# Gates ahead of values, signs made in the MLP, masked products ahead of the state's, and ScalarE's squares of x2 moved

## What was changed

The list of TensorE's work and those around it are put in another order, in three places.

- Start: the first gate projection goes ahead of the second turn of x, and the first value projection ahead of the third. The signs' operations on ScalarE and VectorE and their two turns on TensorE leave this stage and are done between the steps of the MLP, in other banks. VectorE copies the values of two chunks instead of three, ScalarE those of two instead of one.
- Attention: all masked products of a half are issued together, and the state's products of a chunk follow after both halves (`carried`). ScalarE's squares of x2 go behind the scores' copies and the root for o, into the next chunk's round. The turn of n for chunk 0 moves from the round of c = 2 to that of c = 3, the one for chunk 1 from the round of c = 3 to behind it.
- Banks: the turned n takes bank 1 for chunks 0 and 1, and bank 0 for the others.

```diff
         def g_ps(c):
...
-        sign1_ps, bin2_ps = bank(2), bank(3)
         def vz_ps(c):
...
         decay_ps = banks[:, 0:SC, 0:TB * P + 1]
-        wo_ps, nT_ps, qk_ps, ssq_ps, o_ps = bank(1), bank(0), bank(2), bank(2), bank(3)
+        wo_ps, qk_ps, ssq_ps, o_ps = bank(1), bank(2), bank(2), bank(3)
         def k_bank(c):
...
+        def nT_ps(c):
+            return bank(1 if c < SC else 0)
         def kT_ps(c):
...
         yT_ps = bank(1)
+        sign1_ps, bin2_ps = bank(1), bank(0)
         hid_ps = [bank(0), bank(4), bank(5)]
         def ffn_ps(c, t):
...
             def project_qk(c):
...
                     pe.wait_ge(S["w_qk_ok"], 1)
-                    pe.wait_ge(S["sign1T_ok"], 1)
+                    pe.wait_ge(S["gs_ok"], NC - 1)
                 else:
...
             def turn_k(c):
...
                 if c == 0:
-                    pe.wait_ge(S["bin2T_ok"], 1)
+                    pe.wait_ge(S["gs_ok"], NC)
                 elif c == 1:
                     pe.wait_ge(S["dec_ok"], NC)
-                elif c >= 3:
-                    pe.wait_ge(S["nT_ok"], c - 2)
                 for s in range(SC):
...
                 if c == 0:
-                    pe.wait_ge(S["v_ok"], NC - 1)
-                    pe.wait_ge(S["v_act"], 1)
+                    pe.wait_ge(S["v_ok"], NC - 2)
+                    pe.wait_ge(S["v_act"], 2)
                     pe.wait_ge(S["zb_ok"], NC)
...
-            def outputs(c, t):
-                if t % TB == 0:
-                    pe.wait_ge(S["attd_ok"], HALVES * c + t // TB + 1)
-                    pe.wait_ge(S["attp_ok"], HALVES * c + t // TB + 1)
-                if t == 0 and c == 0:
+            def outputs(c, a):
+                pe.wait_ge(S["attd_ok"], HALVES * c + a + 1)
+                pe.wait_ge(S["attp_ok"], HALVES * c + a + 1)
+                if a == 0 and c == 0:
                     pe.wait_ge(S["state_ok"], 1)
-                if t == 0 and c >= 1:
+                if a == 0 and c >= 1:
                     pe.wait_ge(S["osq_ok"], c)
                     pe.wait_ge(S["ogs_ok"], c)
-                if t % TB == 1:
-                    pe.wait_ge(S["state_ok"], c + 1)
-                for h in range(H):
-                    rows = slice(h * E, (h + 1) * E)
-                    ins = pe.matmul(o_ps[rows, cols(t)], v[:, c * TC + t, rows], att[:, c % 2, h, cols(t)],
-                                    start=True, stop=(t % TB == 0), skip_group_check=True)
-                if t % TB == 1:
-                    ins = pe.matmul(o_ps[:, cols(t)], state[:, c % 2, t // TB, :], qk[:, c, cols(t)],
+                for t in range(a * TB, (a + 1) * TB):
+                    for h in range(H):
+                        rows = slice(h * E, (h + 1) * E)
+                        pe.matmul(o_ps[rows, cols(t)], v[:, c * TC + t, rows], att[:, c % 2, h, cols(t)],
+                                  start=(t == 0), stop=(t % TB == 0), skip_group_check=True)
+            def carried(c):
+                pe.wait_ge(S["state_ok"], c + 1)
+                for s in range(SC):
+                    t = s * TB + 1
+                    ins = pe.matmul(o_ps[:, cols(t)], state[:, c % 2, s, :], qk[:, c, cols(t)],
                                     start=False, stop=True, skip_group_check=True)
-                if t == TC - 1:
-                    ins.then_inc(S["o_pe"], 1)
+                ins.then_inc(S["o_pe"], 1)
             def sum_squares(c):
...
                     pe.wait_ge(S["x2_ok"], c)
+                if c >= 2:
+                    pe.wait_ge(S["nT_ok"], c - 1)
                 pe.wait_ge(S["og_ok"], c + 1)
...
             def turn_n(c):
                 pe.wait_ge(S["n_ok"], c + 1)
-                if c < NC - 1:
-                    pe.wait_ge(S["state_ok"], min(c + 3, NC))
+                if c < SC:
+                    pe.wait_ge(S["x2_ok"], c + 2)
+                else:
+                    pe.wait_ge(S["state_ok"], NC)
                 if c >= 1:
...
                 for t in range(TC):
-                    ins = pe.transpose(nT_ps[:, cols(t)], n_sb[:, c % 2, t, :], ident[:, :])
+                    ins = pe.transpose(nT_ps(c)[:, cols(t)], n_sb[:, c % 2, t, :], ident[:, :])
                 ins.then_inc(S["nT_pe"], 1)
             def turn_sign1():
                 pe.wait_ge(S["sign1_ok"], 1)
-                pe.wait_ge(S["gs_ok"], NC - 1)
+                pe.wait_ge(S["x2_ok"], NC)
                 for j in range(NF):
...
             def turn_bin2():
                 pe.wait_ge(S["bin2_ok"], 1)
-                pe.wait_ge(S["gs_ok"], NC)
+                pe.wait_ge(S["nT_ok"], NC)
                 for j in range(NF):
...
             def turn_y(c):
...
                 if c == 0:
-                    pe.wait_ge(S["x2_ok"], NC)
+                    pe.wait_ge(S["sign1T_ok"], 1)
                 else:
...
                 if n == 0:
-                    pe.wait_ge(S["nT_ok"], NC)
+                    pe.wait_ge(S["bin2T_ok"], 1)
                     pe.wait_ge(S["sign1T_ok"], 1)
...
             keep_busy(2)
+            project_g(0)
             turn_x(1)
-            project_g(0)
+            project_vz(0)
             turn_x(2)
-            project_vz(0)
             project_g(1)
...
             project_vz(2)
-            turn_bin2()
             project_vz(3)
-            turn_sign1()
             decay(0)
...
                     project_qk(2)
+                if c == NC - 1:
+                    turn_n(0)
                 outputs(c, 0)
-                outputs(c, 1)
                 if c == 0:
...
                     project_qk(3)
-                outputs(c, 2)
-                outputs(c, 3)
-                if c >= 2:
-                    turn_n(c - 2)
+                outputs(c, 1)
+                carried(c)
                 if c >= 1:
...
                 sum_squares(c)
+            turn_n(1)
             up(0)
...
                 down(n - 2)
+                if n == 2 * NI - 1:
+                    turn_sign1()
                 if n == 2 * NI:
...
                     turn_y(0)
+                if n == 3 * NI:
+                    turn_bin2()
                 if n == 3 * NI + 1:
...
             def copy_nT(c):
                 act.wait_ge(S["nT_pe"], c + 1)
-                act.activation(nT[:, c, :], nT_ps, ACT.Copy).then_inc(S["nT_ok"], 1)
+                act.activation(nT[:, c, :], nT_ps(c), ACT.Copy).then_inc(S["nT_ok"], 1)
             def silu(n):
...
-            def signs():
+            def make_sign1():
                 act.wait_ge(w12_in, 32)
                 act.activation(sign1[:, :, :], w1_in[:, :, :], ACT.Sign).then_inc(S["sign1_ok"], 1)
+            def make_sign2():
                 act.activation(sign2[:, :], w2_in[:, :], ACT.Sign).then_inc(S["sign2_ok"], 1)
             def copy_sign1T():
...
             copy_xT(0)
+            silu_g(0)
             copy_xT(1)
-            silu_g(0)
-            signs()
             copy_xT(2)
+            copy_xT(3)
             silu_g(1)
-            copy_xT(3)
             silu_g(2)
...
             soft_z(1)
-            copy_bin2T()
-            copy_sign1T()
+            copy_v(NC - 2)
             decays(0)
+            copy_v(NC - 1)
             soft_z(2)
-            copy_v(NC - 1)
             decays(1)
...
                     decays(3)
-                if c >= 2:
-                    root_x2(c - 2)
                 if c >= 1:
                     root_o(c - 1)
+                if c >= 2:
+                    squares_x2(c - 2)
+                    root_x2(c - 2)
+                if c == NC - 1:
+                    copy_nT(0)
                 square_o(c)
-                if c >= 2:
-                    copy_nT(c - 2)
                 if c < NC - 1:
                     copy_k(c + 1)
-                if c >= 1:
-                    squares_x2(c - 1)
+            squares_x2(NC - 2)
             root_x2(NC - 2)
             root_o(NC - 1)
+            copy_nT(1)
             nc.scalar.preload_act_table_set("silu_and_others")
...
                 silu(n)
+                if n == NI:
+                    make_sign1()
                 if n == 2 * NI - 2:
                     copy_nT(NC - 1)
+                if n == 2 * NI - 1:
+                    copy_sign1T()
+                    make_sign2()
+                if n == 3 * NI:
+                    copy_bin2T()
                 if n == 2 * NI + 1:
...
                               None, ALU.mult).then_inc(S["w_qk_ok"], 1)
-            magnitude2()
-            scale_sign2()
             z_start(1)
             copy_v(1)
+            z_end(0)
             z_start(2)
-            copy_v(2)
-            z_end(0)
+            z_end(1)
             z_start(3)
-            z_end(1)
             scale_qk(0)
...
                     moments1(n // NI - 1)
+                if n == NI:
+                    magnitude2()
+                if n == 2 * NI:
+                    scale_sign2()
                 if n == 2 * NI + 1:
```

## What the kernel has to compute

```python
def block(x):                                # x: (8, 256, 128)
    h = rms(x, attn_norm_w)
    q, k, v = h @ Wq, h @ Wk, h @ Wv         # 4 heads, 16 wide for q and k, 32 for v
    glog = log_sigmoid(h @ Wgk1 @ Wgk2 + bgk2) / 16
    o = gla_chunk(q, k, v, glog)             # causal, with a carried state
    g = h @ Wg
    o = rms(o, gnorm_w) * (g * sigmoid(g))
    x2 = o @ Wo + x
    n = rms(x2, mlp_norm_w)
    return x2 + (silu(n @ W_gate) * (n @ W_up)) @ W_down      # inner width 352

def ffn(x):
    h = gelu(x @ (alpha1 * sign(w1)).T + b1)                  # alpha: row mean of |w|
    return h @ (alpha2 * sign(w2)).T + b2

x = layernorm(x + block(x))
x = layernorm(x + ffn(x))
```

## Baseline

| | |
|---|---|
| time, median of 3 | 117.6 us (117.57 to 118.34) |
| the profiled execution | 117.64 us, span 115.8 us |
| TensorE (PE) busy | 106.9 us, 92% |
| VectorE (DVE) busy | 77.5 us, 67% |
| ScalarE (ACT) busy | 62.0 us, 54% |
| GpSimd (POOL) busy | 40.1 us, 35% |
| granted TensorE clock, mean | 0.99 |
| TensorE on the chain that ended last | 77% |

### Profiler output for the unedited kernel

The page is one execution under the profiler, slowest core; times in us unless marked ns, Lnnn a source line. Parts: engine busy times, 40 slices in busy tenths (PEclk is TensorE's granted clock), DMA queues, the critical chain, the costliest instruction groups (busy, mean ns, idle before and its releaser), DMA issues.

```text
span 115.8 us, 2343 instructions
## 1 busy us (share of the span) xinstructions
PE 106.9 (92%) x811; PEld 79.6 (69%) x811; DVE 77.5 (67%) x272; ACT 62.0 (54%) x124; POOL 40.1 (35%) x74
## 2 busy tenths in 40 slices
PE   6977999999998989899999999999999999999940
PEld 6764769676675858584666664666669999999830
DVE  3998659899385667845395264398198475756892
ACT  4655579585264585956962205222357656555350
POOL 6465000005004080531109961505315653030451
PEclk9999999999999999999999999999999999999995
DMA  2974700001110000000000000000000000303014
GB/s 71 263 189 138 197 5 0 0 6 34 40 45 23 0 8 0 0 0 6 0 0 3 0 0 3 6 0 0 0 0 0 0 6 0 91 0 91 0 47 134
DMA packets 7514, 4.07 MB, mean 35 GB/s; under 512 B 1840, under 2 KB 7056, under 8 KB 7504
## 3 DMA queue, kind: packets, MB, share of 16 engines
q1 hardware_dynamic: 6752, 3.73, 11.9%
q10 hardware_dynamic: 752, 0.21, 0.8%
HBM read 2.49 MB, written 1.05 MB: 31 GB/s over the span
## 4 chain that ended last, share of the span: by engine, by line
PE 77%; DVE 10%; issue 5%; DMA 3%; SPq 1%; ACT 1%; POOLq 1%; POOL 0%; DVEq 0%
PE banks L590 9%; PE banks L550 9%; PE banks L524 8%; PE banks L531 8%; PE banks L381 5%; PE banks L463 4%; PE banks L438 4%; PE banks L397 3%; PE banks L487 3%; PE banks L576 3%; PE banks L578 3%; DMA xs<-_attn_hidden_states_dram 3%; PE banks L407 3%; PE banks L466 3%; PE banks L477 3%
## 5 line engine op out<-in xcount | busy, mean ns | idle before, releaser
L291 POOL TENSOR_SCALAR_AFFINE_SELECT att<-att 128x256 f32<-128x256 f32 x16 | 5.9, 407 | 31.0 <-ACT att L756 31.0
L827 ACT ACTIVATE hid<-banks,b_col,alpha 128x512 f32<-128x512 f32 x16 | 12.2, 776 | 7.6 <-PE banks L578 7.6
L550 PEld LDWEIGHTS banks<-w_down,act_T 128*128 128x128 f32 (+1 forms) x96 | 12.4, 191 | 5.6 <-issue 3.9
L1115 DVE TENSOR_TENSOR act_T<-banks,gate_s 128x512 f32<-128x512 f32 (+1 forms) x12 | 8.2, 687 | 11.8 <-PE banks L531 7.9
L799 ACT ACTIVATE gate_s<-banks 128x512 f32<-128x512 f32 (+1 forms) x12 | 6.9, 593 | 14.2 <-PE banks L524 14.2
L590 PEld LDWEIGHTS banks<-bin2T,hid 128*128 128x128 f32 x96 | 12.4, 191 | 0.9
L550 PE MATMUL banks<-w_down,act_T 128*128 128x128 f32 (+1 forms) x96 | 12.6, 276 | 0.2 <-DVE act_T L1115 0.2
L590 PE MATMUL banks<-bin2T,hid 128*128 128x128 f32 x96 | 12.6, 275 | 0.0
L524 PE MATMUL banks<-nT,w_gu 128*128 128x512 f32 (+1 forms) x24 | 12.3, 593 | 0.0
L531 PE MATMUL banks<-nT,w_gu 128*128 128x512 f32 (+1 forms) x24 | 12.3, 592 | 0.0
L344 POOL TENSOR_TENSOR ln_rs<-ln_ve,minus_half 128x1 f32<-128x1 f32 (+1 forms) x7 | 5.3, 754 | 12.6 <-DVE ln_ve L1159 12.6
(11 more groups left out here) (133 smaller groups left out, 229.2 us busy)
## 6 DMA issues: line engine op xcount, KB each, us to landing
xs<-_attn_hidden_states_dram SPq DMA_DIRECT2D x8, 128.0 KB, 3.4
out_dram<-xh SPq DMA_DIRECT2D x3, 256.0 KB, 2.3
w_in<-in_L_ffn_w_dram SPq DMA_DIRECT2D x2, 256.0 KB, 3.4
k_up<-qk SPq DMA_DIRECT2D x12, 32.0 KB, 2.0
out_dram<-xh SPq DMA_DIRECT2D x3, 64.0 KB, 1.6
gu_in<-in_L_attn_W_gate_dram SPq DMA_DIRECT2D x1, 176.0 KB, 3.1
gu_in<-in_L_attn_W_up_dram SPq DMA_DIRECT2D x1, 176.0 KB, 3.0
w_down<-in_L_attn_W_down_dram SPq DMA_DIRECT2D x2, 64.0 KB, 2.4
```

Of the source, the lines that this page charges most:

```text
L550: ins = pe.matmul(down_ps[c % 2][:, cols(t)], act_T[0:IW[j], n % 3, cols(t)], w_down[0:IW[j], j, :], start=(j == 0 and t == 0), stop=(j == ...
L827: act.activation(hid[:, n % 4, :], hid_ps[n % 3], ACT.Gelu, bias=b1_col[:, j:j + 1], scale=alpha1[:, j:j + 1]).then_inc(S["hid_ok"], 1)
L1115: dve.tensor_tensor(act_T[0:IW[j], n % 3, :], up_ps[n % 2][0:IW[j], :], gate_s[0:IW[j], n % 2, :], ALU.mult).then_inc(S["act_ok"], 1)
```

## On the chip

New time over old: 0.984, so faster.

The changed kernel takes 116.0 us (median; before 117.95 us in the same measurement), a ratio of 0.984 with a 95% interval of 0.981 to 0.987. Measured a second time, beside other kernels, it took 116.37 us against 117.76, ratio 0.987 (0.984 to 0.990). So it is 1.3 to 1.6% faster. In the profile of the first measurement, of an execution of 117.91 us, TensorE worked at half its rate until 10.6 us, so the trace read here as "after" is that of the second measurement, with a span of 114.5 us (116.24 us for the execution).

The account below looks back on a forecast made before the run. TensorE, busy 92% of the span, was taken to bound the kernel, so only its standstills could yield time. 117.6 - 0.6 (start) - 1.2 (attention rounds) + 0.4 (given back) = 116.2 us, 115.3 to 117.5 in 8 cases of 10.

Parts of the forecast that it names:

- the attention rounds: Attention: masked products no longer wait for the state (0.5 us), mask wait (0.4 us) shortened, unlisted gaps beside; gain 1.2 us.
- given back: Entry to the MLP: third gate product needs the first silu, behind ScalarE's copy of n and table load; loses some 0.4 us.
- the moved signs: Two turns of the signs, 0.47 and 0.44 us, leave the start and come back in the full MLP: net zero.
- The start: Projections fill some 0.9 of 1.5 us waits for scaled x; two new waits of about 0.3 us; net 0.3 to 0.8, say 0.6.
- The decays: End of the start: with the signs' turns gone too, the decays begin about 1.5 us earlier.
- the turn of n that was to fill the wait of the last round: Last attention round: a turn of n fills TensorE's wait, counted within the rounds' 1.2 us.
- ScalarE's squares of x2: Attention rounds: ScalarE copies the scores ahead of its squares, which shortens the 0.4 us wait for the masks.
- The other side: Longer ScalarE queue becomes the chain into the MLP, signs' copies delay silus, start gives nothing: 118.6 us; slower by over 1%: 0.07.

## Afterwards

### Why the prediction was right, and where its steps were off

The forecast was 116.2 us (115.3 to 117.5) from 117.6; measured were 116.0 us against 117.95, and in a second measurement 116.37 us against 117.76. The mechanism held: TensorE is the limit, and time was gained where it stood still. Of its terms, the attention rounds gave 0.5 us more than forecast, 0.2 us more was given back, and the moved signs, put at nothing, cost some 0.4 us that a larger gain of the rest of the start had to cover. That these errors partly cancel in the sum is luck.

**The main cause.** The changed order shortens the attention rounds: with only that part changed (masked products together and the state's behind them, squares of x2 and turns of n moved) the kernel took 116.76 us against 117.76, ratio 0.990, so it gives 1.0 us. Reordering the start adds the rest: with only the start changed (gate and value projections ahead of turns of x, signs moved into the MLP) it took 117.15 us, ratio 0.9947, so it gives 0.6 us. The two add up to 1.6 us; the whole change gained 1.4 to 1.9 us.

**The start, forecast a net 0.6 us.** By the times the size held, 0.6 us with an interval of 0.3 to 0.9. The working did not give it: 0.9 us of gaps used, less two new waits of 0.3 us, is 0.3 us, the low end of what was forecast. Of its mechanism most held: gate and value projections fill TensorE's waits for the scaled x, and new waits appear ahead of the last gate projection (0.41 us) and for copied values (0.37 us), forecast as 0.3 us each. A third one, 0.33 us for the first copied xT ahead of the first gate projection, was not foreseen, so that 1.5 us of waits gave way to 1.1 us. The decays were to begin 1.5 us earlier. They began 0.70 us earlier in a trace that was 0.4 us late from its first turn of x, and 0.92 us earlier (20.12 us) in the trace with ScalarE's squares put back, whose first turn of x came 0.1 us late. That is about 1.0 us at an equal start; with the 0.26 us that the first decay products became shorter it is 1.3 us, and less 0.91 us of turns it leaves 0.4 us by the traces.

**The moved signs, forecast as net zero.** This step was probably off. With the signs made and turned in the start, and all else as changed, the kernel took 115.88 us, and the whole change beside it 116.37 us (intervals of the ratios 0.980 to 0.986 and 0.984 to 0.990, which overlap, and the whole change had 116.0 us when first measured, so the sign is likely and not certain). The traces give 0.4 us: taking 0.91 us of turns out of the start brought the scores forward by only 0.56 us, because TensorE then waited 0.37 us for values that VectorE copies, while in the MLP, where it has hardly a gap, 0.96 us were paid. The argument "what is moved is paid again elsewhere" was applied to the payment and not to the gain.

**The attention rounds, forecast 1.2 us gross.** This term was too small. With the attention part alone, the stretch from the first decay to the last output projection went from 35.62 to 34.53 us, 1.09 us less, and that includes a new wait of 0.59 us; without the wait the rounds gave 1.7 us. The forecast counted the waits that the list names (0.5 us for the state, 0.4 us for the masks) and some unlisted gaps. It did not count what the grouping itself saves. The chain of waits of the kernel before, in the round of c = 1:

```profile
35.62 0.35 DVE state L998
35.97 0.04 issue
36.02 0.42 PE banks L463 x8
36.44 0.42 PE banks L466 x2
36.86 0.57 PE banks L463 x16
37.43 0.42 PE banks L466 x2
```

and of the changed kernel, in the same round:

```profile
34.37 0.65 PE banks L462 x16
...
35.13 0.65 PE banks L462 x16
35.78 0.64 PE banks L470 x4
```

Before, the state's products come as two pairs of 0.42 us, each behind masked products; after, as one group of four in 0.64 us. That is 0.20 us for the same matmuls, beside the wait for the state that has gone. An estimate from these rows: four chunks at 0.20 us make 0.8 us, and with 0.5 us for the state and 0.4 us for the masks it is 1.7 us. What the grouping is worth by itself was not run; it is read from the traces. Net of what was given back, 0.8 us was forecast for this part, and alone it gave 1.0 us.

**Given back: forecast 0.4 us at the third gate product of the MLP, behind ScalarE's table load.** The place was wrong, and the loss larger. In the changed kernel that product waits for nothing; 0.59 us are lost earlier, ahead of the output projection of chunk 2. It reuses the bank of the turned n of chunk 0, and so needs ScalarE's copy of it (48.05 us, 0.58 us long), which stands behind the root for o, the squares and the root of x2. So the turn of n that was to fill the wait of the last round did fill it, and brought a longer one behind it. But the limit that the forecast named is real and lies right behind: with that copy put ahead of the squares, the kernel took 115.88 us (ratio 0.979 to 0.986, so the times do not set it apart from the whole change). In its trace the wait was gone and the first down product came only 0.2 us sooner, counted from the first turn of x, and not 0.6 us, since the last chunk's normalization (VectorE, from 53.16 us) and the first silu of the MLP (54.93 us, table load just ahead of it) stood where they had stood and now held TensorE.

**ScalarE's squares of x2.** The forecast counted their move as a gain, a shorter wait for the masks. With the squares alone put back in their old place, the kernel took 116.3 us, ratio 0.986, between the two ratios of the whole change (0.984 and 0.987): the mask wait of 0.39 us returned and the wait of 0.59 us went. So the net gain of the rounds comes from the rest of the attention part, the new order on TensorE, and not from this move.

**The other side, forecast as 118.6 us, from a longer ScalarE queue into the MLP.** It did not come. ScalarE's queue did hold TensorE in the last round, for 0.6 us, and the signs' copies in the MLP held nothing: the wait there, 0.2 us for act_T, is as long as before.

Of the table load, the Trainium skill ("ScalarE: Activation LUTs", "What ACT_TABLE_LOAD costs") states about 1,283 ns for the load and 1,380 ns more of draining. The trace agrees with the first, 1.28 us; of the second it shows nothing, as the copy ahead of the load ends at 53.67 us, the load runs from 53.69 us, and the first silu starts at 54.98 us, 0.01 us behind its end.

### What to carry to other kernels

Where one engine is full, look at each stage for gaps before moving work out of it: work that fills a gap is free there, and costs its whole length in a stage without one (by the traces here, 0.91 us of turns taken out gave 0.56 us, and cost 0.96 us where they went). What the removal of a listed wait gives cannot be read from the list; look at what ends next on the other engines. Here a wait of 0.59 us went, and with it 0.24 us of the product behind it, which takes 1.13 us after a standstill and 0.89 us without one; a few products later 0.2 us of this was left. Products that need a late operand can be issued as one group behind all that do not: here the wait for the state went, and the state's products of a chunk took 0.64 us instead of 0.84.

### What was not expected of the hardware

How soon TensorE reaches its full rate differs between executions. The row of its warm-up products between the two small ones at the start, in the timelines of the kernel before and of the changed kernel:

```profile
4.31 1.05 PE L608 MATMUL banks<-busy 128*128 128x128 f32 x8
```

```profile
4.35 1.88 PE L615 MATMUL banks<-busy 128*128 128x128 f32 x8
```

The next eight warm-up products, in two executions of the changed kernel, the one above and the one first profiled (117.91 us):

```profile
6.52 1.16 PE L615 MATMUL banks<-busy 128*128 128x128 f32 x8
```

```profile
6.84 2.08 PE L615 MATMUL banks<-busy 128*128 128x128 f32 x8
```

The first eight matmuls took 1.05 and 1.88 us, the next eight 1.16 and 2.08 us, not far from the ratio of the clock's two levels, 2.4 and 1.2 GHz, though the column of the granted clock reads 1.00 over the first 11 us in all of them. The Trainium skill ("TensorE: Matmul & The Clock Gate", "Seeing it yourself") warns that the clock events of a trace can be unreliable; here the length of equal matmuls showed the rate and the column did not.

The new order passes a late start on. In the order of before, TensorE waits for VectorE's scaled x until 10.98 us whether its first turn begins at 7.14 us or, as with the attention part alone, at 7.33 us. In the new order TensorE no longer waits there. With the squares put back, in the whole change and with the copy of n put first, the chains have the end of the first turn of x at 7.92, 8.13 and 8.22 us and the decays at 20.12, 20.34 and 20.43 us, 12.2 us behind it in all three, so that a late start is passed on in full. The kernel before was not profiled with warm-up products as long as 2.08 us, so how much more the new order loses by them is not shown.
